# Joining a two-stage message layer and the attention that follows it into one program

## What was changed

The last attention's program no longer has a block of its own. It becomes a set of generators, one for each engine, that stop at marked points; the message phase's program takes them a step further at chosen points in its last full cycle and around the last pair's second stage, and then runs them to their end. Attention's beginning is put in another order for this (`begin_behind`). Its places in SBUF are laid over the message phase's own in a new order, so that what attention writes first lies on what stage A has finished with; its two front banks in PSUM are stage A's ring, and the PSUM banks of both stages are ordered anew. The input norm of attention's first pair moves into the last full cycle. The loops themselves are unchanged.

```diff
+class AttentionPlaces:     # the same tiles as before, in another order
...
+class AttentionPhase:
+    def __init__(self, nc, core, places, is_first):
...
+        def tensor(pe):
...
+            def begin_behind():
+                transpose_h(0)
+                yield
+                splits.wait_split(pe, 1)
+                project(0, 0, 0)
+                yield
+                project(0, 0, 1)
+                yield
+                splits.wait_split(pe, 2)
+                values(0, 0)
+                splits.wait_split(pe, 3)
+                project(0, 1, 0)
+                project(0, 1, 1)
+                yield
+                values(0, 1)
+                transpose_h(1)
+                yield
+                project(1, 0, 0)
+                yield
+                project(1, 0, 1)
+                values(1, 0)
+                yield
+                scores(0, 0, 0)
+                project(1, 1, 0)
+                project(1, 1, 1)
+                scores(0, 0, 1)
+                values(1, 1)
...
+        def scalar(act):
+            def begin_behind():
+                splits.act_high(act, 0, 1)
+                yield
+                splits.act_high(act, 1, 2)
+                constants.wait(act)
...
+                yield
+                high_h(0)
+                yield
+                copy_q(0, 0, 0)
+                splits.act_high(act, 2, 3)
+                copy_q(0, 0, 1)
+                yield
+                norm.act_rstd(act, 1)
+                yield
+                high_h(1)
+                copy_q(1, 1, 0)
+                copy_q(1, 1, 1)
+                yield
+                norm.act_rstd(act, 2)
+                for c in range(C):
+                    exps(0, 0, c)
...
+        def vector(dve):
+            def begin_behind():
+                splits.dve_low(dve, 0, 1)
+                yield
+                splits.dve_low(dve, 1, 2)
+                yield
+                low_h(0)
+                yield
+                splits.dve_low(dve, 2, 3)
+                norm.dve_moments(dve, 1, 1)
+                yield
+                constants.wait(dve)
                 dve.wait_ge(bqk_set.sem, bqk_set.base + 1)
+                take_values(0, 0, 0)
                 copy_k(0, 0, 0)
                 copy_k(0, 0, 1)
+                yield
+                take_values(0, 0, 1)
+                low_h(1)
+                yield
+                take_values(1, 1, 0)
+                yield
+                norm.dve_moments(dve, 2, 0)
+                take_scores(0, 0, 0)
+                shift_scores(0, 0)
+                copy_k(1, 1, 0)
+                copy_k(1, 1, 1)
+                take_scores(0, 0, 1)
+                shift_scores(0, 1)
+                take_values(1, 1, 1)
+                invert_sums(0, 0)
+                low_h(2)
...
@@ graph_phases @@
+        with ExitStack() as inner:
+            last_places = AttentionPlaces(nc, core, inner, False)
         parts = core.weights.places(ctx, [f"graph_weight{j}" for j in range(Weights.MOST)])
...
+        B.U, B.ctx, A.ctx, A.U = ps(B, "U"), ps(B, "ctx"), ps(A, "ctx"), ps(A, "U")
+        B.ring = [ps(B, "ring0"), ps(B, "ring1")]
+        A.ring = [ps(A, "ring0"), ps(A, "ring1")]
...
+        last = AttentionPhase(nc, core, last_places, False)
@@ sync @@
-            x2.finish(sp, lambda k, parity: store(B2, x2, k, parity), False)
+            x2.load_ahead(sp, 0)
+            store(B2, x2, NP - 3, 1)
+            x2.load_ahead(sp, 1)
+            A2.all_used(sp)
+            behind = last.sync(sp)
+            next(behind)
+            store(B2, x2, NP - 2, 0)
+            store(B2, x2, NP - 1, 1)
+            x2.all_stored(sp)
+            for _ in behind:
+                pass
@@ tensor, cycle_2 and after the loop @@
                 if more:
                     A2.pe_transpose_h(pe, k + 2)
+                else:
+                    for slot in range(2):
+                        pe.wait_ge(A2.free[slot].sem, at(A2.free[slot], NP, 0))
+                    next(behind)
                 B2.pe_linear(pe, k, B2.weights[2], 0, 6)
                 B2.pe_linear(pe, k, B2.weights[2], 1, 7)
                 B2.pe_context(pe, k, 0)
                 if more:
                     A2.pe_messages(pe, k + 2, 0, 0)
+                else:
+                    next(behind)
                 B2.pe_context(pe, k, 1)
...
+            next(behind)
             B2.pe_transpose_h(pe, NP - 1)
+            next(behind)
             B2.pe_messages(pe, NP - 1, 0, 0)
...
             B2.pe_linear(pe, NP - 1, B2.weights[2], 1, 7)
+            next(behind)
             B2.pe_context(pe, NP - 1, 0)
+            next(behind)
             B2.pe_context(pe, NP - 1, 1)
+            next(behind)
+            A2.all_used(pe)
+            B2.all_used(pe)
+            for _ in behind:
+                pass
@@ scalar, after the loop @@
             cycle_2(NP - 2, False, True)
+            A2.all_used(act)
+            next(behind)
+            B2.act_h(act, NP - 1)
             B2.act_rstd(act, NP - 2)
...
+            next(behind)
+            for side, half in ((0, 0), (0, 1), (1, 0), (1, 1)):
                 B2.act_messages(act, NP - 1, side, half)
             B2.act_exp_u(act, NP - 1)
+            next(behind)
             B2.act_rstd(act, NP - 1)
+            for _ in behind:
+                pass
@@ vector, after the loop @@
             cycle_2(NP - 2, 0, False, B2, NP - 3)
+            next(behind)
+            B2.dve_low_h(dve, NP - 1)
             B2.dve_normalise(dve, NP - 2)
...
+            next(behind)
             B2.dve_lin(dve, NP - 1, 0)
             B2.dve_weighted(dve, NP - 1, 1)
             B2.dve_delta_t(dve, NP - 1, 1)
             B2.dve_lin(dve, NP - 1, 1)
-            norm2.dve_xhat(dve, NP)
+            next(behind)
             B2.dve_context(dve, NP - 1, 0)
             B2.dve_context(dve, NP - 1, 1)
+            next(behind)
             B2.dve_normalise(dve, NP - 1)
             B2.final(dve, nc.vector, NP - 1)
+            for _ in behind:
+                pass
@@ gpsimd @@
             cycle_2(NP - 2, 0, False, True)
+            behind = last.gpsimd(pool)
+            next(behind)
             B2.final(pool, nc.gpsimd, NP - 2)
+            for _ in behind:
+                pass
@@ graph_layers_kernel @@
-        attention_phase(nc, core, True)
+        first_phase(nc, core)
         graph_phases(nc, core)
-        attention_phase(nc, core, False)
```

More of the change, by code:

```diff
@@ L317, in finish, with load_ahead, all_stored @@
         pairs = self.core.pairs
[L318 to L324, removed]
+        ahead = not is_last
         store(pairs - 3, 1)
         if ahead:
-            load_ahead(0)
+            self.load_ahead(sp, 0)
         store(pairs - 2, 0)
         if ahead:
-            load_ahead(1)
+            self.load_ahead(sp, 1)
         store(pairs - 1, 1)
         if not ahead:
-            for s in self.stored:
-                sp.wait_ge(s.sem, s.base + s.per * pairs)
+            self.all_stored(sp)
+    def load_ahead(self, sp, j):
+        self.core.x_ahead = True
+        sp.wait_ge(self.stored[j].sem, self.stored[j].base + self.stored[j].per * (self.core.pairs - 2))
+        sp.dma_start(self.pair(j), self.core.dram["x_mid"][G * j:G * j + G].rearrange("g p d -> p g d")
+                     ).then_inc(self.loaded[j].sem, 16)
+    def all_stored(self, sp):
+        for s in self.stored:
+            sp.wait_ge(s.sem, s.base + s.per * self.core.pairs)
 class NormPlaces:
@@ L456, in wait_filled, with __init__ @@
     engine.wait_ge(core.filled.sem, core.filled.base + 8)
[L459 to L465, removed]
+class AttentionPlaces:
+    def __init__(self, nc, core, ctx, is_first):
+        tag, phase = ("l0", 0) if is_first else ("l3", 3)
         def sb(name, shape, dt=F32):
             return ctx.enter_context(nc.sbuf_tensor(f"{tag}_{name}", shape, dt))
+        self.weights = core.weights.places(ctx, Weights.NAMES[phase])
+        self.s = sb("s", [P, G, R, C, P])
@@ L469, in attention_phase @@
         if is_first:
-            bv, bo = sb("bv", [P, D])[:, :], sb("bo", [P, D])[:, :]
+            self.xb = sb("xb", [P, G, D])
+        else:
+            self.probs = sb("probs", [P, G, R, C, P])
+            self.o = sb("o", [P, G, C, R, HD])
+        if is_first:
+            self.oT_f = sb("oT", [P, G, C, P])
+        self.hT = Split(sb("hT_hi", [P, C, T], F32R), sb("hT_lo", [P, C, T], F32R))
+        self.bias = sb("bias", [P, 2, G, P])
+        self.adj = sb("adj", [P, 2, G, P])
+        self.qT = sb("qT", [P, 2, C, T])
@@ new lines, in __init__ @@
+        self.kT = sb("kT", [P, 2, C, T])
+        self.v = sb("v", [P, 2, G, HEADS, HD])
+        if is_first:
+            self.probs = sb("probs", [P, G, R, C, P])
+        else:
+            self.oT_f = sb("oT", [P, G, C, P])
+        self.probsT = sb("probsT", [P, G, C, R, P])
+        self.s_max = sb("s_max", [P, G, R, C])
+        self.s_shift = sb("s_shift", [P, G, R, C])
```

(213 more changed lines are left out.)

15 lines of the change are left out of this document (3 added, 12 removed).

## The program it belongs to

```python
h = relu(layernorm(x))                       # third layer: messages, two stages l = 0, 1
for l in range(2):
    m_left, m_right = h @ W_left[l].T, h @ W_right[l].T
    u = where(upper or diagonal, h @ m_left.T, h @ m_right.T) / sqrt(384)   # by edge
    e = exp(u) * adj
    ctx = (e / sum(e)) @ (h @ W_lin[l].T + b_lin[l])
    h = relu(layer_norm(ctx, ln_a[l], ln_b[l]))
x = x + h
h = relu(layernorm(x))                       # fourth layer: attention with 12 heads of 32
q, k, v = h @ Wq + bq, h @ Wk + bk, h @ Wv + bv
s = q @ k.T / sqrt(32) + beta * adj          # -9e15 where adj is 0
x = x + softmax(s) @ v
```

## Where the time went without the edit

| | |
|---|---|
| time, median of 3 runs (lowest, highest) | 3115.03 us (3110.97, 3116.23) |
| profiled execution: its own time; span | 3115.52 us; 3113.7 us |
| PE busy | 3036.8 us, 98% |
| DVE busy | 2421.8 us, 78% |
| ACT busy | 1649.2 us, 53% |
| POOL busy | 1070.1 us, 34% |
| transfers, mean over the span | 48 GB/s |

### One profiled run, no edit

How to read it: one execution, slowest core, us unless ns; L and a number is a source line. 1 busy time by engine, 2 the same in 40 slices (tenths; PEclk the granted TensorE clock), 3 DMA queues, 4 the chain that set the end, 5 groups by cost and what they waited for, 6 DMA issues and landing times. The chain is left out here.

```text
span 3113.7 us, 81063 instructions
## 1 busy us (share of the span) xinstructions
PE 3036.8 (98%) x27200; PEld 2789.0 (90%) x27200; DVE 2421.8 (78%) x5046; ACT 1649.2 (53%) x5686; POOL 1070.1 (34%) x1097
## 2 busy tenths in 40 slices
PE   8999999988999999999999999999999979999998
PEld 7999999978999999999988999999999879999997
DVE  7888888876778877887777777777777758778776
ACT  6888888873333333333333333333333348888887
POOL 3333333323434344434443222222221224444433
PEclk9999999999999999999999999999999989999999
DMA  4111111102111111011102111111111111111110
GB/s 150 44 42 47 43 45 42 42 31 85 39 40 33 36 39 40 29 40 39 40 30 80 51 51 45 42 48 51 51 51 51 36 45 48 52 54 52 48 53 33
DMA packets 145230, 149.21 MB, mean 48 GB/s; under 512 B 9744, under 2 KB 142736, under 8 KB 145168
## 3 DMA queue, kind: packets, MB, share of 16 engines
q1 hardware_dynamic: 145168, 148.42, 15.2%
HBM read 98.05 MB, written 50.33 MB: 48 GB/s over the span
## 5 line engine op out<-in xcount | busy, mean ns | idle before, releaser
L854 ACT ACTIVATE l_probs<-l_s,l_s_shift 128x128 f32<-128x128 f32 x1536 | 595.6, 400 | 12.8 <-DVE l_s_shift L1009 12.7
L854 ACT ACTIVATION_READ_ACCUMULATOR l_probs<-l_s,l_s_shift 128x1 f32 x1536 | 305.4, 199 | 0.0
L861 ACT ACTIVATE l_probsT<-l_back 128x512 f32<-128x512 f32 x384 | 216.9, 599 | 146.8 <-PE l_back L696 146.7
L111 PE MATMUL second_ring<-graph_weight_hi,second_hT_hi 128*128 128x384 f32 x768 | 282.5, 368 | 0.3 <-DVE second_hT_lo L1629 0.3
L1000 DVE TENSOR_TENSOR l_s<-l_SO,l_bias 128x1536 f32<-128x1536 f32 x128 | 224.6, 1755 | 60.9 <-PE l_SO L687 42.8
L111 PE MATMUL first_ring<-graph_weight_hi,first_hT_hi 128*128 128x384 f32 x768 | 267.1, 348 | 0.5 <-DVE first_hr L1684 0.5
L113 PE MATMUL first_ring<-graph_weight_hi,first_hT_lo 128*128 128x384 f32 x768 | 258.5, 337 | 0.0
L113 PE MATMUL second_ring<-graph_weight_hi,second_hT_lo 128*128 128x384 f32 x768 | 258.2, 336 | 0.0
L112 PE MATMUL first_ring<-graph_weight_lo,first_hT_hi 128*128 128x384 f32 x768 | 258.1, 336 | 0.0
L112 PE MATMUL second_ring<-graph_weight_lo,second_hT_hi 128*128 128x384 f32 x768 | 257.8, 336 | 0.0
L1826 POOL TENSOR_SCALAR second_t<-second_t 128x768 f32<-128x768 f32 x63 | 174.9, 2776 | 237.5 <-DVE second_t L1776 237.5
(11 more groups left out here) (222 smaller groups left out, 9481.4 us busy)
## 6 DMA issues: line engine op xcount, KB each, us to landing
x_mid<-x SPq DMA_DIRECT2D x96, 384.0 KB, 2.5
x<-x_mid SPq DMA_DIRECT2D x96, 384.0 KB, 3.2
x<-in_x SPq DMA_DIRECT2D x32, 384.0 KB, 3.2
out<-x SPq DMA_DIRECT2D x32, 384.0 KB, 2.5
l_adj<-in_adj SPq DMA_DIRECT2D x64, 128.0 KB, 2.9
first_adj<-in_adj SPq DMA_DIRECT2D x64, 128.0 KB, 2.4
second_adj<-in_adj SPq DMA_DIRECT2D x64, 128.0 KB, 2.1
first_adjT<-in_adjT SPq DMA_DIRECT2D x32, 128.0 KB, 2.4
```

The costliest lines, as they stand in the source:

```text
L111: nc.tensor.matmul(out, lh, rh, start=c == 0, stop=False)
L854: ins = nc.scalar.activation(probs[:, g, r, c, :], s[:, g, r, c, :], ACT.Exp, bias=s_shift[:, g, r, c:c + 1], accum_out=s_sum[:, g, c, r:r ...
L861: nc.scalar.activation(probsT[:, g, c].rearrange("p r k -> p (r k)"), back[slot][:, :], ACT.Copy).then_inc(back_free[slot].sem, 1)
```

## Forecast, written ahead of the run

TensorE, busy 98% of the span, was taken to bound the kernel. Of at most 22 + 6 = 28 us at the seam, about 20 us would be saved (75 to 55), giving 3095 us, range 3087 to 3105.

## On the chip

The kernel needs nearly the same time, 0.16% less.

The changed kernel takes 3108.79 us (median of 19 runs, 3107.07 to 3110.63), the kernel before in the same comparison 3114.79 us (19 runs, 3110.88 to 3116.23). The ratio is 0.9984 with a 95% interval of 0.9978 to 0.9991: faster by about 6 us, where 20 were forecast. The profiled execution took 3109.75 us, its span is 3107.7 us.

What follows compares the result with a forecast made beforehand.

Steps and rivals of the forecast that it cites:

- TensorE's stop at the seam is what can be won, at most 28 us: Seam between message phase and last attention: 22 us of TensorE idle plus 6 us lost to low clock could return.
- The loops keep their pace under the new places in memory: Loops around the seam: the same instructions, so they should keep their pace.
- The way to the other side: Loops: new places in memory cost half a microsecond in each of 64 pair cycles, 32 us, giving 3127 us; slower 0.05.
- VectorE, with as much work as TensorE, will be some 83% busy, so the seam shrinks from 75 us to 55, by 20 us: Seam: VectorE's 46.0 us of work at 83% busy takes 55 us in place of 75, saving about 20 us.
- If TensorE keeps working, the clock stays up: Seam: work after the gaps runs at 1.2 GHz; 12.3 us would take half as long at full clock, 6 us lost.
- The barrier is a gap of 8.02 us that goes: Seam: one of TensorE's named gaps, the 8.02 us barrier, is removed by the change.
- Attention's scores wait for the last pair to free its places, and the first softmax follows them: Seam: a wait expected to remain after the change, one reason not all comes back; no size given.

## Review

### Why the gain was a third of the forecast

The main cause, stated outright: mixing attention's beginning into the last pair's stage filled the gaps it was aimed at, but two waits that the kernel before does not show came up and took back two thirds of the 17.8 us that the kernel gains when both are removed. A 6.48 us wait of VectorE for the load of attention's third pair, issued behind the last store of the message layer, was part of a stop of TensorE of 10.42 us; with that load put between the last two stores the stop was 3.85 us and the kernel took 3103.2 us in place of 3108.8. TensorE also waited 4.79 us for attention's first values, which stood on VectorE behind the normalising of the last pair but one; with the values taken first the kernel took 3102.9 us. With both moved it took 3096.9 us, 17.8 us under the 3114.7 us of the kernel before in that comparison, where the forecast for the change had been 20.

Point by point:

- *TensorE's stop at the seam is what can be won, at most 28 us.* The place held, and the bound was not exceeded. The gain lies between the last scores of stage A and attention's first scores of its second pair: 84.04 us before, 77.68 after, 65.23 with both moves.
- *The loops keep their pace under the new places in memory.* This held: the message layer's loop takes 809.61 us before and 808.97 after, the rest behind the seam 562.2 and 561.3. The way to the other side, slower loops, did not come.
- *VectorE, with as much work as TensorE, will be some 83% busy, so the seam shrinks from 75 us to 55, by 20 us.* This is the step that failed. Over the same work the seam shrank by 6.4 us, and VectorE was busy 49.62 of 77.68 us, 64%, against 57% before (48.15 of 84.04). The 83% stood on no row; it was set as if VectorE always had work that it could do; in fact its next instruction in order could not start, for want of x, or stood behind work that nothing needed yet. The forecast had read the amount of work from the rows and not its order, nor SyncE's order, though both are plain in the diff: `all_stored` ahead of the rest of attention's loads, `dve_moments(2)` ahead of `take_scores(0, 0, 0)`. Even with both moves VectorE was busy only 74% (48.18 of 65.23 us). That the gain of 17.8 us with both moves lies so near the 20 is in part luck: the seam bounded by the same work was 84 us long before the change, not 75.
- *If TensorE keeps working, the clock stays up.* The condition was not met. In and behind the 10.42 us stop the granted clock was 0.50 over 2530 to 2540, the 1.2 GHz level. With the first values moved alone, the clock over 2475 to 2500 was 1.00 in place of 0.91. The Trainium skill, page "TensorE: Matmul & The Clock Gate", section "What's actually happening", says that the throttled state is the default and activity releases it; this trace agrees, with 0.50 in and behind the stop, 0.83 in the next 10 us, in which TensorE worked for 8.72, and 1.00 from 2550 to 2560.
- *The barrier is a gap of 8.02 us that goes.* It went, but without the mixing that was worth nothing. With the one program, the new places and the new order of attention's beginning but no mixing the kernel took 3116.0 us against 3114.7 before, and a wait of 7.98 us for attention's first split stood in the barrier's place. What the change gained, it gained by the mixing.
- *Attention's scores wait for the last pair to free its places, and the first softmax follows them.* In part: the first graph's scores came without such a wait, and the second graph's waited. With both moves that wait is still 3.85 us, and the mean clock of the seam is 0.92. In these 3.85 us VectorE ends the last pair's addition, takes the third pair's statistics and only then the scores (1.76 us); whether another order would shorten the wait was not tested.

### What to carry to other kernels

When work is drawn forward past a seam, draw forward what it waits for: list, for each instruction that will now run earlier, the load it needs and what that load is queued behind, and ask which place it really waits for (here the second-last pair's, freed 22 us before the load went out). In queues that run in order, count the order ahead of the amount: VectorE's 97 instructions, 48 to 50 us of busy time, fit into 65 us only after two statements were moved, and took 78 us before that. A barrier's wait in a trace is not yet what its removal brings; what stands behind it, here the split on VectorE, may take as long.

### What the runs showed of the hardware

VectorE and GpSimd slowed each other where the mixing made them meet. VectorE's pair of normalising instructions took 2.02 and 2.27 us beside GpSimd's normalising of attention's second pair, and 1.15 and 1.14 us without it (2523.03 and 2524.10 in the same trace). GpSimd's own two rows took 1.93 and 2.24 us there, and 1.61 each in the run with the first values moved ahead. A small sum of two SBUF tiles took 1.72 us in place of the 0.42 us that it takes later in the same seam. VectorE's timeline of the kernel after:

```profile
2468.32 1.85 DVE L192 TENSOR_TENSOR l_wq_lo<-weight_raw,l_wq_hi 128x1152 fp32r<-128x1152 f32 x1
2470.68 0.69 DVE L1844 TENSOR_TENSOR first_uw<-first_U,first_w 128x512 f32<-128x512 f32 x1 [0.51 <-PE first_U L1686]
2471.41 1.72 DVE L1848 TENSOR_TENSOR first_u<-first_uw 128x256 f32<-128x256 f32 x1
...
2478.77 0.42 DVE L1848 TENSOR_TENSOR second_u<-second_uw 128x256 f32<-128x256 f32 x1
...
2481.74 1.35 DVE L192 TENSOR_TENSOR l_wv_lo<-weight_raw,l_wv_hi 128x1152 fp32r<-128x1152 f32 x1
```

GpSimd's timeline of the same kernel:

```profile
2468.14 2.77 POOL L1970 TENSOR_SCALAR second_t<-second_t 128x768 f32<-128x768 f32 x1 [9.69 <-DVE second_t L1920]
2470.99 1.85 POOL L1975 TENSOR_TENSOR x<-x,second_t 128x768 f32<-128x768 f32 x1
2492.77 1.93 POOL L406 TENSOR_TENSOR xhat<-x,in_moments 128x384 f32<-128x384 f32 x2 [19.92 <-ACT in_rstd L398]
2494.65 2.24 POOL L413 TENSOR_TENSOR xhat<-xhat,in_rstd 128x384 f32<-128x384 f32 x2
```

The slow sum begins 0.42 us after GpSimd's addition and ends at 2473.13, just behind its end at 2472.84. The Trainium skill, page "SBUF — State Buffer", section "SBUF: two separate sides", says that a VectorE instruction with two SBUF inputs and a GpSimd instruction that reads SBUF exclude each other for the whole instruction; this row agrees with it. The weight split at 2468.32 does not: it too has two SBUF inputs, and it ran from start to end inside GpSimd's instruction of 2468.14 to 2470.91, in 1.85 us where the next weight's took 1.35. The product with one operand in PSUM at 2470.68 took 0.69 us, as it does at 2511.07 with GpSimd idle. About 2 us of the 4.79 us wait were of this kind (4.29 - 2.29), and with the first values moved ahead VectorE's pair took 1.56 and 1.36 us. No run took that contention away by itself, so its share in the time, and in the 5.9 us that this move gave, stays open.
